# Attention of a sandwich layer: value matmuls two key tiles behind the scores, and the normalization of a head moved into the next head

## What was changed

`pt` gets three parts, used in turn by key tiles. The value matmuls of key tile kt - 2 are issued behind the scores of kt; the last two follow at the head's end. The operands of head h + 1 (`aug_prep`: the copies or DMAs into `qa` and `ka`, the maxima of |k|) are issued behind the bound of head h, and its Abs behind the first exp of head h, into `oddh`, which it shares with the result of odd heads. At a head's end the unnormalized result is copied from `atps` to `ivr`, and then the row of sums is inverted (`use_lnexp_iv` is false, so that the branch with Ln and Exp isn't built). The spreading matmul and the multiplication of head h come behind the first scores of head h + 1 (`emit_post`), with the matmul now going to `atps`.

```diff
-                    nc.sbuf_tensor(f"s{s}_pt", [128, S], BF16) as pt,
+                    nc.sbuf_tensor(f"s{s}_pt", [128, 3 * S], BF16) as pt,
...
-        for h in range(H):
+        def aug_prep(h):
+            if h >= H:
+                return
             c, half, b = h // 2, h % 2, h % 2
...
+        def emit_absq(h):
+            if h >= H:
+                return
+            b = h % 2
             em.emit("scalar", lambda e, b=b: e.activation(
-                pt[0:64, :], qa[0:64, b * S:(b + 1) * S], AF.Abs),
-                waits=[(sqa, None), (dv, None),
-                       (pe, attv_last.get(h - 1, 0))])
+                absq[0:64, :], qa[0:64, b * S:(b + 1) * S], AF.Abs),
+                waits=[(sqa, None), (sod, None), (dv, None)])
+
+        def emit_M(h):
+            b = h % 2
             for nb in range(4):
                 em.emit("tensor", lambda e, nb=nb: e.matmul(
                     scps[0:65, nb * 512:(nb + 1) * 512], mke[:],
-                    pt[0:64, nb * 512:(nb + 1) * 512], start=True, stop=True),
+                    absq[0:64, nb * 512:(nb + 1) * 512], start=True, stop=True),
                     inc=pe if nb == 3 else None,
                     waits=([(dv, None), (ac, None)] if nb == 0 else []))
...
+        def emit_scores(h, kt, negm):
+            b = h % 2
             for nb in range(4):
+                w = []
+                if nb == 0:
+                    if kt == 0:
+                        w = [(dv, negm)]
+                    else:
+                        w = [(ac, exp_cnt[(h, kt - 1)])]
...
+        def emit_exp(h, kt):
+            p = kt % 3
+            w = [(pe, sc_cnt[(h, kt)])]
+            if kt >= 3:
+                w.append((pe, attv_cnt[(h, kt - 3)]))
+            em.emit("scalar", lambda e, p=p: e.activation(
+                pt[:, p * S:(p + 1) * S], scps[:], AF.Exp), waits=w)
...
+        def emit_attv(h, kt):
+            p = kt % 3
+            for nb in range(4):
+                w = []
+                if nb == 0:
+                    w = [(ac, exp_cnt[(h, kt)])]
+                    if kt == 0:
+                        w.append((dv, mult_done.get(h - 1, 0)))
...
+        def emit_evac(h):
+            em.emit("vector", lambda e: e.tensor_copy(ivr[0:64, :],
+                                                      atps[0:64, :]),
+                    waits=[(pe, attv_cnt[(h, NT - 1)])])
...
+                em.emit("vector", lambda e: e.reciprocal(
+                    ivr[64:65, :], atps[64:65, :]),
+                    waits=[(pe, attv_cnt[(h, NT - 1)])])
...
+        def emit_post(h):
...
                 em.emit("tensor", lambda e, nb=nb: e.matmul(
-                    scps[0:64, nb * 512:(nb + 1) * 512],
+                    atps[0:64, nb * 512:(nb + 1) * 512],
                     sb["ones32"][64:65, 0:64],
                     ivr[64:65, nb * 512:(nb + 1) * 512], start=True, stop=True),
...
             if half == 0:
                 em.emit("vector", lambda e, qsl=qsl: e.tensor_tensor(
-                    attn[0:64, qsl], atps[0:64, :], ivr[0:64, :], ALU.mult))
+                    attn[0:64, qsl], ivr[0:64, :], atps[0:64, :], ALU.mult),
+                    waits=[(pe, None)])
...
+        aug_prep(0)
+        emit_absq(0)
+        for h in range(H):
+            negm = emit_M(h)
+            aug_prep(h + 1)
+            emit_scores(h, 0, negm)
+            emit_exp(h, 0)
+            emit_post(h - 1)
+            emit_absq(h + 1)
+            emit_scores(h, 1, negm)
+            emit_exp(h, 1)
+            emit_scores(h, 2, negm)
+            emit_exp(h, 2)
+            emit_attv(h, 0)
+            for kt in range(3, NT):
+                emit_scores(h, kt, negm)
+                emit_exp(h, kt)
+                emit_attv(h, kt - 2)
+            emit_attv(h, NT - 2)
+            emit_attv(h, NT - 1)
+            attv_last[h] = attv_cnt[(h, NT - 1)]
+            emit_evac(h)
+        emit_post(H - 1)
```

More of the change, by code:

```diff
@@ L26 @@
 ENGS = ("sync", "gpsimd", "tensor", "vector", "scalar")
+USE_LNEXP_IV = False
 _CACHE = {}
@@ L146, in build_nc @@
     ctx = {"nc": nc, "dr": dr, "sb": sb, "em": em, **sems}
+    ctx["use_lnexp_iv"] = USE_LNEXP_IV
     _p0(ctx)
@@ L280, in _seq @@
                 ):
+                    ctx["absq"] = oddh
                     _p3_attn(ctx, s, qpk, kpk, vsb, big32, pt, ivfm, oddh,
@@ L429, in _p3_attn @@
     sqa, ska, sod = ctx["sqa"], ctx["ska"], ctx["sod"]
+    absq = ctx["absq"]
     with (
@@ L438, in _p3_attn @@
         attv_last = {}
-        exp_last = {}
+        attv_cnt = {}
+        exp_cnt = {}
         mult_done = {}
-        for h in range(H):
+        sc_cnt = {}
+        def aug_prep(h):
+            if h >= H:
+                return
             c, half, b = h // 2, h % 2, h % 2
@@ L474, in _p3_attn @@
                 ALU.min, ALU.mult), waits=[(pe, None)])
[L475 to L502, removed]
@@ L503, in _p3_attn @@
-            em.emit("vector", lambda e: e.reciprocal(ivr[64:65, :],
-                                                     atps[64:65, :]),
-                    waits=[(pe, None)])
-            for nb in range(4):
+            return dv.n
+        def emit_scores(h, kt, negm):
+            b = h % 2
+            for nb in range(4):
+                w = []
[4 more added lines that the diff above has]
+                        w = [(ac, exp_cnt[(h, kt - 1)])]
+                em.emit("tensor", lambda e, kt=kt, nb=nb, b=b: e.matmul(
+                    scps[:, nb * 512:(nb + 1) * 512],
+                    ka[:, b * S + kt * 128:b * S + kt * 128 + 128],
+                    qa[:, b * S + nb * 512:b * S + (nb + 1) * 512],
+                    start=True, stop=True),
+                    inc=pe if nb == 3 else None, waits=w)
+            sc_cnt[(h, kt)] = pe.n
@@ new lines, in emit_exp @@
+        def emit_exp(h, kt):
[5 more added lines that the diff above has]
+                pt[:, p * S:(p + 1) * S], scps[:], AF.Exp), waits=w)
+            exp_cnt[(h, kt)] = ac.n
+        def emit_attv(h, kt):
[6 more added lines that the diff above has]
+                        w.append((dv, mult_done.get(h - 1, 0)))
+                em.emit("tensor", lambda e, kt=kt, nb=nb, h=h, p=p: e.matmul(
+                    atps[0:65, nb * 512:(nb + 1) * 512],
+                    vsb[:, kt * VW + h * 65:kt * VW + (h + 1) * 65],
+                    pt[:, p * S + nb * 512:p * S + (nb + 1) * 512],
+                    start=(kt == 0), stop=(kt == NT - 1)),
+                    inc=pe if nb == 3 else None, waits=w)
+            attv_cnt[(h, kt)] = pe.n
@@ new lines, in emit_evac @@
+        def emit_evac(h):
+            em.emit("vector", lambda e: e.tensor_copy(ivr[0:64, :],
+                                                      atps[0:64, :]),
+                    waits=[(pe, attv_cnt[(h, NT - 1)])])
+            ctx[f"_cpA{h}"] = dv.n
+            if ctx.get("use_lnexp_iv", True):
+                em.emit("scalar", lambda e: e.activation(
+                    ivr[64:65, :], atps[64:65, :], AF.Ln),
+                    waits=[(pe, attv_cnt[(h, NT - 1)])])
+                em.emit("scalar", lambda e: e.activation(
+                    ivr[64:65, :], ivr[64:65, :], AF.Exp, scale=-1.0))
+                ctx[f"_iv{h}"] = ("ac", ac.n)
+            else:
+                em.emit("vector", lambda e: e.reciprocal(
+                    ivr[64:65, :], atps[64:65, :]),
+                    waits=[(pe, attv_cnt[(h, NT - 1)])])
+                ctx[f"_iv{h}"] = ("dv", dv.n)
@@ L507, in _p3_attn @@
+        def emit_post(h):
+            if h < 0:
+                return
+            c, half = h // 2, h % 2
+            qsl = slice(c * S, (c + 1) * S)
+            for nb in range(4):
+                w = []
+                if nb == 0:
+                    eng, val = ctx[f"_iv{h}"]
+                    w = [(ac if eng == "ac" else dv, val),
+                         (dv, ctx[f"_cpA{h}"])]
                 em.emit("tensor", lambda e, nb=nb: e.matmul(
-                    scps[0:64, nb * 512:(nb + 1) * 512],
+                    atps[0:64, nb * 512:(nb + 1) * 512],
@@ L517, in _p3_attn @@
                 em.emit("vector", lambda e, qsl=qsl: e.tensor_tensor(
-                    attn[0:64, qsl], atps[0:64, :], ivr[0:64, :], ALU.mult))
+                    attn[0:64, qsl], ivr[0:64, :], atps[0:64, :], ALU.mult),
+                    waits=[(pe, None)])
             else:
                 em.emit("vector", lambda e: e.tensor_tensor(
-                    oddh[0:64, :], atps[0:64, :], ivr[0:64, :], ALU.mult),
-                    waits=[(sod, odd_dma.get(h - 2, 0))])
+                    oddh[0:64, :], ivr[0:64, :], atps[0:64, :], ALU.mult),
@@ L523, in _p3_attn @@
+                    waits=[(pe, None), (sod, odd_dma.get(h - 2, 0))])
                 em.emit("sync", lambda e, qsl=qsl: e.dma_start(
```

## The program it belongs to

```python
def attn(x, wq, bq, wk, bk, wv, bv, wo, bo):      # 16 heads of 64, S = 2048, EMBED = 1024
    q = jnp.einsum('bsd,hde->bhse', x, wq) + bq    # k, v alike
    scores = jax.nn.softmax(jnp.einsum('bhse,bhte->bhst', q, k) / 8, axis=-1)
    att = jnp.einsum('bhst,bhte->bhse', scores, v)
    return att.transpose(0, 2, 1, 3).reshape(b, s, h * e) @ wo.T + bo

x = x + layernorm(attn(layernorm(x), ...))
x = x + layernorm(ffn(layernorm(x), ...))          # quantized linear, conv, silu, quantized linear
```

## The kernel as it stood

| | before |
|---|---|
| time, median of 3 | 11219.06 us (11218.27 to 11220.26) |
| the profiled execution's own time | 11221.71 us |
| its span (slowest core) | 11220.2 us |
| granted TensorE clock, mean of the span | 0.537 on every core |
| busy: PE / DVE / ACT | 4841.5 / 5271.0 / 1176.6 us |
| reciprocal of the sums, 32 times | 414.6 us |
| exp, 512 times | 961.0 us |
| scores, 512 groups of four matmuls | 976.0 us |
| value matmuls, 512 groups of four | 961.7 us |
| landing of a DMA, medians of the page's list | 2.6 to 9.1 us |

### Profiler output for the unedited kernel

How to read it: one execution, slowest core, us unless ns; L and a number is a source line. 1 busy time by engine, 2 the same in 40 slices (tenths; PEclk the granted TensorE clock), 3 DMA queues, 4 the chain that set the end, 5 groups by cost and what they waited for, 6 DMA issues and landing times. The chain is left out here.

```text
span 11220.2 us, 68616 instructions; the slowest of 8 cores (11201.5 to 11220.2 us)
## 1 busy us (share of the span) xinstructions
PE 4841.5 (43%) x17398; PEld 1897.0 (17%) x17510; DVE 5271.0 (47%) x12356; ACT 1176.6 (10%) x714; POOL 19.5 (0%) x53
## 2 busy tenths in 40 slices
PE   1755555542134444444417555555422444444441
PEld 0311111111011122221103111111111211222210
DVE  4221111215776777776642111121155766767765
ACT  0122222220000000000001222222200000000000
POOL 0000000000000000000000000000000000000000
PEclk9755555556555555555557555555565555555555
DMA  5000000001220000000040000000012000000002
GB/s 167 10 3 3 3 3 3 6 11 38 101 102 4 3 4 4 4 4 4 6 133 10 3 3 3 3 3 6 14 38 77 4 4 4 3 4 4 4 4 92
DMA packets 59203, 252.57 MB, mean 23 GB/s; under 512 B 6720, under 2 KB 6848, under 8 KB 55232
## 3 DMA queue, kind: packets, MB, share of 16 engines
q1 hardware_dynamic: 50208, 230.88, 5.9%
q0 software_dynamic: 8608, 17.30, 1.0%
HBM read 185.77 MB, written 67.11 MB: 23 GB/s over the span
## 5 line engine op out<-in xcount | busy, mean ns | idle before, releaser
L503 DVE RECIPROCAL s_ivfm<-s_atps 1x2048 f32<-1x2048 f32 x32 | 414.6, 12955 | 2964.9 <-PE s_atps L495 2964.9
L819 PE MATMUL s_fp<-s_w2q,s_gq 128*128 128x512 bf16 x1984 | 1011.8, 610 | 1363.8 <-DVE s_gq L254 1207.5
L745 PE MATMUL s_hps<-s_xqfm,s_w1q 128*128 128x130 bf16 (+1 forms) x8192 | 1045.5, 308 | 1156.4 <-DVE s_tcv L773 853.9
L495 PE MATMUL s_atps<-s_pt,s_vsb 128*65 128x512 bf16 x2048 | 961.7, 623 | 1114.9 <-ACT s_pt L488 1114.9
L488 ACT ACTIVATE s_pt<-s_scps 128x2048 bf16<-128x2048 f32 x512 | 961.0, 1877 | 2078.0 <-PE s_scps L482 2078.0
L745 PEld LDWEIGHTS s_hps<-s_xqfm,s_w1q 128*128 128x128 bf16 x8192 | 808.2, 138 | 1412.7 <-issue 1412.7
L482 PE MATMUL s_scps<-s_qa,s_ka 65*128 65x512 bf16 x2048 | 976.0, 630 | 83.6 <-DVE s_qa L472 83.6
L778 ACT ACTIVATE s_tcv<-s_tcv 128x4096 f32<-128x4096 f32 x32 | 115.7, 3616 | 4467.3 <-DVE s_tcv L773 4467.3
L495 PEld LDWEIGHTS s_atps<-s_pt,s_vsb 128*65 128x65 bf16 x2048 | 276.7, 160 | 1817.3 <-issue 1816.3
L819 PEld LDWEIGHTS s_fp<-s_w2q,s_gq 128*128 128x128 bf16 x2048 | 140.0, 104 | 2216.2 <-issue 2216.2
L753 DVE SCALAR_TENSOR_TENSOR s_hrot<-s_hps,iwcol,s_ivfm 128x130 f32<-128x130 f32 (+1 forms) x1024 | 362.0, 354 | 242.8 <-PE s_hps L745 139.3
(11 more groups left out here) (113 smaller groups left out, 3175.3 us busy)
## 6 DMA issues: line engine op xcount, KB each, us to landing
s_xint<-x SPq DMA_DIRECT2D x64, 512.0 KB, 3.8
p0st<-w_t SPq DMA_DIRECT2D x8, 2048.0 KB, 9.1
p0st<-w_t SPq DMA_DIRECT2D x32, 512.0 KB, 3.3
x2scr<-s_x2t SPq DMA_DIRECT2D x32, 512.0 KB, 2.9
s_wst<-w_t SPq DMA_DIRECT2D x16, 1024.0 KB, 5.2
s_wst<-w_t SPq DMA_DIRECT2D x32, 512.0 KB, 3.2
fscr<-s_ft SPq DMA_DIRECT2D x32, 512.0 KB, 2.6
s_frl<-fscr SPq DMA_DIRECT2D x32, 512.0 KB, 4.2
```

What stands on the lines that cost most here:

```text
L495: em.emit("tensor", lambda e, kt=kt, nb=nb, h=h: e.matmul(atps[0:65, nb * 512:(nb + 1) * 512], vsb[:, kt * VW + h * 65:kt * VW + (h + 1) * ...
L503: em.emit("vector", lambda e: e.reciprocal(ivr[64:65, :], atps[64:65, :]), waits=[(pe, None)])
L745: j0=j0, j1=j1, t0=t0: e.matmul(ps[:, j0:j1], w1q[:, dc * DH + cc * 128:dc * DH + cc * 128 + 128], xqfm[:, dc * S + t0 + j0:dc * S + t0 + j1],
L819: e.matmul(ps[:, nb * 512:(nb + 1) * 512], gq, w2q[:, cc * D + nb * 512:cc * D + (nb + 1) * 512], start=(cc == 0), stop=(cc == HC - 1)),
```

## Measured

Change in run time: -9.2%.

The changed kernel takes 10191.28 us (median of 8, 10180.21 to 10205.43) against 11222.27 us: a ratio of 0.908, 95% interval 0.907 to 0.909, so 1031 us less.

The account below looks back on a forecast made before the run. It took each head as a serial chain of TensorE and ScalarE taking turns; 23.7 + 17.3 - 10.5 = 30.5 us saved a head, 32 heads, gave 10240 us. It predicted 10230 us, between 9840 and 10300.

Parts of the forecast that it names:

- the sum: Whole kernel: 23.7 + 17.3 - 10.5 = 30.5 us saved a head, 32 heads, 976 us, so 10240 us.
- A key step: Key loop: value matmuls run under the exp, a step falls from 5.77 to 4.08 us, 23.7 us a head.
- The stretch between heads: Between heads: reciprocal stays on the path; broadcast matmuls to bound's matmul leave, 16.5 us, and copies, 0.8 us in the mean.
- The late second exp: Start of a head: second exp queues behind the next head's Abs, 7.1 us more than before in the mean.
- The head's end: After the last exp: evacuation copy before the reciprocal adds 2.4 us, two waiting value groups 1.0 us.
- The clock: TensorE in attention: low clock held likelier, but not by much, mixture possible; full clock brings the time near 9850 us.
- the rival that the prediction held less likely: Loop steps: TensorE busier, full clock granted, 0.85 us less for each of 448 steps, near 9850 us; no chance in numbers.
- The strongest way to the other side: Key loop: PSUM sharing slows steps to 5.8 us or more, late second exp outgrows boundary's gain: 11260 us; slower 0.02.

## Review

### Why the prediction was right

- *What the change is worth.* 10230 us was predicted, and 10191 us measured, inside the range. The main cause is the one that carried the sum: value matmuls that ran alternately with the exps now run under them, since they come two key tiles later. A key step fell from 5.77 to 4.04 us (4.08 predicted), because ScalarE waits for one group of matmuls, 2.16 us, instead of two, 3.89 us. Putting the lag alone into the kernel before gave 10410 us, 7.4% less; undoing the lag alone in the changed kernel lost 7.1 points of its 9.2%, at 10998 us, so that the new order between heads is worth the other 2.2%.
- *The stretch between heads.* The prediction held that the reciprocal would stay on the path and that broadcast, copy, multiply, maximum and Abs would leave it. From the reciprocal's start to the next head's first exp, 36.15 us (37.73 where the next head's operands are copied on VectorE) became 19.61: 17.3 us less in the mean, as predicted. The sum counted it 32 times, though, and between the 16 heads of each of the two sequences there are only 30 such stretches, so that 35 us of the sum had nowhere to come from.
- *The late second exp.* Predicted: 7.1 us more than before, since it queues behind an Abs that waits for the multiply, and for a DMA behind odd heads. Measured: 11.47 and 14.5 us from the first exp to the second, against 5.77, so 7.2 us more in the mean of 28 heads. The first and the last head of a sequence, with 4.04 and 8.83 us, have no such wait, so that the mean of all 32 is 6.4. With the Abs moved from behind the first exp to behind the ninth, the distance became 8.83 us in all heads but the first of each sequence, and the kernel took 10108 us. The Abs shares its tile with the odd heads' result; that sharing is the DMA's 3 us.
- *The head's end.* Predicted: 3.4 us more from the last exp to the reciprocal, of which 1.0 us for the two groups of value matmuls that wait there. Measured: 6.58 us in the mean instead of 4.08, so 2.5. This is the term that was mis-sized, through the clock. The last twelve value matmuls run back to back, and in their course the full clock is granted in most heads (3.82 us for the twelve in one). Where the low clock stayed longest the end is 7.5 us, as predicted.
- *The clock.* The prediction took the low clock (0.50) for the likeliest case, with a mixture possible, and the full clock as the range's lower end. It was a mixture, mostly of the low clock: four of 32 heads on the slowest core had steps of 3.2 us. They gave 27 us there, and the shorter ends 29 us, together 56 us; the measured time is 49 us under the sum of 10240 us. That the clock seems to explain all of it is in part luck, since the other misses nearly cancel: steps at the low clock of 4.04 us and not 4.08 gave 18 us, the late second exp in 28 heads and not 32 gave 22, and of the 32 stretches between heads in the sum two don't exist, which took back 35. The busy shares of TensorE that the prediction named, 59% and 84% of a step, are 62% and 88% by the waits of 2.17 us in 5.77 and 0.47 us in 4.04. The other end of the range was real: with one idle matmul (its weights are zero) in 14 of a head's 16 steps, to fill TensorE's pauses of 0.47 us, the clock rose in each head, and the kernel took 9903 us. That the chip would grant it was the rival that the prediction held less likely, and for this change it was right to. The Trainium skill's page "TensorE: Matmul & The Clock Gate" says in Part 1 that the chip throttles TensorE by default and that activity releases it, to one of two levels. The trace agrees, with 0.50 and 1.00 in the attention of every run, but for the run with the idle matmuls, where some heads were granted 0.81 for a time.
- *The strongest way to the other side*, a slowing of exp and matmuls through their sharing of PSUM, didn't appear: the exp takes 1.88 us in both kernels, and a group of four matmuls 1.9 us.

What stays open is which of the small differences between heads let the clock rise in four of them and not in the others.

### What to carry to other kernels

Where two engines take turns through one buffer that can't be doubled, look for the work that doesn't need it: delayed by a step or two, it runs under the other engine, and the step is what the buffer still forces into a row, here the exp and one group of matmuls. When work is moved into the next stage's start, follow each engine's order there: one early Abs, in front of an exp that was ready, cost up to 5.7 us a head, and none when it stood in a gap. And after a change that packs TensorE, read the granted clock of the stretch: small pauses that are left can cost more than the work that would fill them.

### What the runs showed of the hardware that was not expected

- More matmuls made the kernel faster: 448 idle ones in all, and 288 us less, through the clock alone. In one head, steps at a granted 0.50 took 4.04 us and steps at 1.00 took 3.2 us.
- Once granted, the full clock mostly stayed until the head's end, although TensorE then paused longer in each step: for 1.31 us of 3.2 in the changed kernel, where the same loop at 0.50 has pauses of 0.47 us of 4.04. It stayed so in 39 of the changed kernel's 41 heads with such steps on the eight cores, and fell back inside the loop in the other two, in one of them after 27 us. With the Abs moved behind the ninth exp it fell back in 8 of 33.
- A third value, between the two levels, was seen in two runs: with the Abs moved, 0.80 on one core's first QKV stage against 0.99 on another's in the same execution, and with the idle matmuls 0.81 in the second QKV stage of four cores and in two to five heads on six. The page "TensorE: Matmul & The Clock Gate" of the Trainium skill names a limit to 13/16 (0.81) in Part 1, for dense matmuls on three or more cores of a die. Here all eight cores do the same dense QKV stage, and most of the time at 0.99, while 0.81 came in attention too, with TensorE busy for 31.6 of 44 us, so that the trace agrees with the value and not with the rule.
